# Softmax sums spread by one product and inverted as a full tile, with norms, masks and weight conversions in another order

**Profile.** One profiled execution on the slowest core, in us unless ns is written; L12 is line 12 of the kernel. 1 busy time (PEld: TensorE's weight loads), 2 busy tenths in 40 slices (PEclk: granted clock), 3 DMA queues, 4 the chain that ended last, 5 costly groups with the idle time before them and its releaser, 6 DMA issues. The chain is left out here.

```text
span 2320.8 us, 38328 instructions
## 1 busy us (share of the span) xinstructions
PE 2082.9 (90%) x12243; PEld 1637.1 (71%) x12280; DVE 1439.6 (62%) x2997; ACT 1129.7 (49%) x1606; POOL 666.3 (29%) x654
## 2 busy tenths in 40 slices
PE   4488989769999997588999988899999999999997
PEld 3255655445555554477988877798889888998887
DVE  7755666436555654357666655567676767676674
ACT  5366666446565653232222233455465645564554
POOL 4154654443131310434687700001000010001001
PEclk9799999869999998798999999999999999999998
DMA  2333434410000000941547559999899989999863
GB/s 100 96 109 123 152 111 158 141 45 10 19 28 0 0 1 19 277 136 50 177 150 223 172 213 390 375 364 364 349 379 376 377 342 366 377 378 361 349 258 119
DMA packets 160128, 466.06 MB, mean 201 GB/s; under 512 B 23779, under 2 KB 94178, under 8 KB 130736
## 3 DMA queue, kind: packets, MB, share of 16 engines
q1 hardware_dynamic: 153040, 457.95, 52.8%
q0 software_dynamic: 7008, 7.18, 1.7%
HBM read 379.65 MB, written 87.56 MB: 201 GB/s over the span
## 5 line engine op out<-in xcount | busy, mean ns | idle before, releaser
L1834 PE MATMUL psum<-k_w,k_basis_h 128*128 128x256 f32 (+1 forms) x3040 | 638.5, 308 | 16.8 <-DVE k_basis_l L1911 16.7
L1834 PEld LDWEIGHTS psum<-k_w,k_basis_h 128*128 128x128 f32 x3040 | 495.0, 192 | 49.8 <-DVE k_basis_l L1911 19.1
L1834 PE MATMUL psum<-k_w,k_basis_l 128*128 128x256 f32 (+1 forms) x1520 | 464.6, 306 | 0.0
L1803 ACT ACTIVATE k_square<-k_a,marks 128x1024 f32<-128x1024 f32 x152 | 173.7, 1143 | 387.6 <-DVE k_a L1930 298.0
L1781 POOL DMA_INDIRECT out<-k_Y,k_token x38 | 69.5, 1830 | 907.5 <-DVE k_Y L1978 820.3
L1834 PEld LDWEIGHTS psum<-k_w,k_basis_l 128*128 128x128 f32 x1520 | 292.0, 192 | 12.2
L1911 DVE SCALAR_TENSOR_TENSOR k_basis_l<-k_square,k_basis_h 128x1024 fp32r<-128x1024 f32 x228 | 279.5, 1226 | 7.8
L801 DVE CUSTOM_DVE_ANT_0 psum<-psum,x_mask_bias 128x512 f32<-128x512 f32 x256 | 176.0, 704 | 144.0 <-PE psum L571 133.8
L1806 ACT ACTIVATE k_square<-k_square 128x1024 f32<-128x1024 f32 x228 | 241.9, 1061 | 7.2
L804 DVE TENSOR_REDUCE s_neg_max<-psum 128x1 f32<-128x512 f32 x256 | 168.0, 686 | 103.8 <-PE psum L571 103.5
L1540 ACT ACTIVATE m_hidden<-psum,m_b 128x512 f32<-128x512 f32 x128 | 88.0, 688 | 292.8 <-PE psum L1482 276.4
(11 more groups left out here) (306 smaller groups left out, 4029.3 us busy)
## 6 DMA issues: line engine op xcount, KB each, us to landing
k_w<-w_split SPq DMA_DIRECT2D x152, 1024.0 KB, 8.2
first_w<-w_split SPq DMA_DIRECT2D x38, 2048.0 KB, 7.9
k_w<-w_split SPq DMA_DIRECT2D x38, 2048.0 KB, 10.4
c_raw<-in_kan_sl_W SPq DMA_DIRECT2D x128, 256.0 KB, 3.7
w_split<-c_high SPq DMA_DIRECT2D x128, 256.0 KB, 2.5
w_split<-c_low SPq DMA_DIRECT2D x128, 256.0 KB, 2.9
listed<-d_blank SPq DMA_DIRECT2D x1, 8712.0 KB, 35.1
first_taken<-listed SPq DMA_DIRECT2D x19, 264.0 KB, 2.8
```

The costliest lines, as they stand in the source:

```text
L1803: ins = act.activation(s, a1[:], ACT.Tanh, bias=const["grid"][:, u:u + 1])
L1834: ins = pe.matmul(o, x[:, r, q, at], w[:, part, q, :], start=(first and q == 0 and i == 0 and opens), stop=(last and q == 3 and i == 2), s ...
```

**Old kernel.**

| what | value |
|---|---|
| median of 3 runs | 2316.0 us (2313.36 to 2317.31) |
| profiled execution: time, span | 2322.61 us, 2320.8 us |
| busy in the span | PE 90%, DVE 62%, ACT 49%, POOL 29% |
| 58 to 116 us (first attention, start) | PE 28.5 of 58 us busy, granted clock 0.74 |
| 232 to 290 us (first attention, steady) | PE 54.9 of 58 us busy, DVE 39.5, clock 1.00 |
| 464 to 522 us (second attention, start) | PE 39.1 of 58 us busy, clock 0.67 |
| 928 to 986 us (MLP stage, start) | PE 33.3 of 58 us busy, clock 0.74, DMA 0.99 |

**Computes.**

```python
x = x + attn(layernorm(x))              # x: 4 x 512 x 256, 16 heads of 16; attn normalises again
x = x + xattn(layernorm(x), ctx, mask)  # keys and values from ctx, masked scores
x = x + ffn(layernorm(x))               # router softmax, top 2 of 8, experts summed by share

# both attentions, per batch and head
scores = q @ k.T / 4                    # 512 x 512
att = softmax(scores)                   # row maximum, exponential, division by the row's sum
out = concat(att @ v) @ w_out + b_out
# ffn
w = top2(softmax(x @ gate_W)), divided by its own sum
mlp[e] = gelu(x @ W1[e] + b1[e]) @ W2[e] + b2[e]
kan[e] = basis(LN(basis(LN(x)) @ sl_W0[e])) @ sl_W1[e] + ...
```

**Change tried.**

`SUM` and `R` become one item `N`: one product of a fixed 128x128 matrix (`spread`) with `OT` writes each head's sum to all 32 rows of that head; VectorE takes the reciprocal of the whole 128x512 tile and multiplies. `N` is the last of unit 2 in a batch's first group, and of unit 5 in the other groups. All norms of the later batches of the first attention move into `prepare`. In the second attention's `prepare`, ScalarE's conversion of `wo`, its wait for the biases, and GpSimd's mask conversions and low part of `wq` come later. In the MLP stage GpSimd splits half of the first `W1` before `low_part(0)`, calls `low_part(b)` ahead of the weight cuts of that turn, and spreads these cuts over three turns, not four; `make_blank` follows the first norm.

```diff
         if not first:
-            put(2, "SUM", -1 if g == 0 else 0, (g - 1) % HG, late=True)
-            put(4, "R", -1 if g == 0 else 0, (g - 1) % HG)
+            put(2 if g == 0 else 5, "N", -1 if g == 0 else 0, (g - 1) % HG, late=True)
...
-    END = [("SUM", 0, HG - 1), ("R", 0, HG - 1), ("OUT", 0, 0), ("OUT", 0, 1)]
+    END = [("N", 0, HG - 1), ("OUT", 0, 0), ("OUT", 0, 1)]
...
     # GpSimd, prepare
                     low_weights(pool, 0)
-                    low_weights(pool, 1)
+                    if not cross:
+                        low_weights(pool, 1)
                     for i, item in enumerate(prologue):
                         n = (0, i)
                         if item[0] in ("T", "K", "Q"):
                             low_part(item, 0, n)
                         if cross and item == ("T", 0, KC - 1):
+                            low_weights(pool, 1)
+                        if cross and item == ("K", 0, 0):
                             pool.wait_ge(mask_in, 16)
                             convert_mask(0, 0)
                             convert_mask(0, 1)
...
     # TensorE
-                    elif kind == "SUM":
+                    elif kind == "N":
                         pe.wait_ge(o_out, b * HG + i + 1)
-                        for t in range(TT):
-                            ins = pe.matmul(out[:, 4 * t:4 * t + 4], OT[:, i % 2, t * P:(t + 1) * P],
-                                            const["pick_sums"], start=True, stop=True)
-                    elif kind == "R":
-                        for back in (1, 2):
-                            wait_read(pe, (n[0], n[1] - back))
-                        for t in range(TT):
-                            ins = pe.matmul(out[:, t * P:(t + 1) * P], inv_rows[:, t].rearrange("p j d -> p (j d)"),
-                                            ident, start=True, stop=True)
+                        ins = pe.matmul(out, const["spread"], OT[:, i % 2, :], start=True, stop=True)
...
     # ScalarE, prepare
-                    high_weights(act)
+                    for i in range(3):
+                        high_weights(act, i)
+                    if not cross:
+                        mark_keys(act)
+                        act.wait_ge(small_in, SMALL)
                     for i, item in enumerate(prologue):
                         n = (0, i)
+                        if cross and item == ("K", 0, 0):
+                            act.wait_ge(small_in, SMALL)
+                            act.wait_ge(bias_scaled, 1)
                         read_item(item, 0, n)
+                        if item == ("Q", 0, 0):
+                            high_weights(act, 3)
...
     # VectorE
-                    elif kind == "SUM":
-                        dve.reciprocal(inv_sums[:].rearrange("p t j -> p (t j)"), src[:, 0:4 * TT]).then_inc(inverted, 1)
+                    elif kind == "N":
+                        o = OT[:, i % 2, :]
+                        dve.wait_ge(norm_step, b * (2 * HG) + 2 * i + 2)
+                        dve.reciprocal(inv_rows[:], src).then_inc(inverted, 1)
                         dve.wait_ge(inverted, b * HG + i + 1)
-                        ins = dve.tensor_copy(inv_rows[:], inv_sums[:].unsqueeze(3).to_broadcast([P, TT, 4, PAD]))
-                    elif kind == "R":
-                        o = OT[:, i % 2, :]
-                        ins = dve.tensor_tensor(o, o, src, ALU.mult)
+                        ins = dve.tensor_tensor(o, o, inv_rows[:], ALU.mult)
...
     # VectorE, prepare and step
-                        norms_of(dve, settled_stats, range(TT, 2 * TT), scratch)
+                        scratch = OT[:].rearrange("p i (t d) -> p (i t) d", d=D)
+                        norms_of(dve, Count(dve, stats_step, stats_steps[0]), range(TT, NT), scratch)
...
                     for u, (early, late) in enumerate(items(g, first, last)):
-                        if not cross and first and u in (2, 4):
-                            norms_of(dve, settled_stats, range((u // 2 + 1) * TT, (u // 2 + 2) * TT), scratch)
...
     # MLP stage, GpSimd: split_weights(0) now splits FC // 2 chunks of W1, calls router.low_part(pool, 0), then the rest
                 split_weights(0)
                 for b in range(1, B):
-                    for n in range((b - 1) * split.each // B, b * split.each // B):
+                    router.low_part(pool, b)
+                    for n in range((b - 1) * split.each // (B - 1), b * split.each // (B - 1)):
                         split.cut(pool, 0, n)
-                    router.low_part(pool, b)
-                for n in range((B - 1) * split.each // B, split.each):
-                    split.cut(pool, 0, n)
...
     # MLP stage, VectorE
-                dispatch.make_blank(dve)
                 statistics = router.statistics_of_x(dve)
                 router.vector(dve, 0, Count(dve, router.step))["norm"]()
+                dispatch.make_blank(dve)
...
     # constants
+    spread = np.zeros((P, P), np.float32)
+    for j in range(4):
+        spread[j * PAD + HD, j * PAD:(j + 1) * PAD] = 1
```

More of the change, by code:

```diff
@@ L179, in attention @@
         OT = sb("OT", [P, 2, S])
-        inv_sums, inv_rows = sb("inv_sums", [P, TT, 4]), sb("inv_rows", [P, TT, 4, PAD])
+        inv_rows = sb("inv_rows", [P, S])
         OT_h, OT_l = sb("OT_h", [P, HG, S], F32R), sb("OT_l", [P, HG, S], F32R)
@@ L190, in attention @@
         new_stats = sem("new_stats")
+        stats_steps = []
         item_ready, item_read = sem("item_ready"), [sem("item_read_0"), sem("item_read_1")]
@@ L282, in load, with normalise_first @@
                 one(X[:, TT:NT, :], x_rows[:, TT:NT, :], x_rest_in)
-        def normalise_first(dve, settled):
+        def normalise_first(dve):
+            settled = Count(dve, stats_step)
             if cross:
@@ L293, in normalise_first @@
             settled.settle()
+            stats_steps.append(settled.n)
             if cross:
@@ L299, in normalise_first, with high_weights, mark_keys @@
                 dve.wait_ge(cleared, 1)
[L301 to L305, removed]
-            act.wait_ge(const_in, 48)
[L307 to L314, removed]
+        def high_weights(act, i):
+            if i in (0, 3):
+                act.wait_ge(wo_in if i else weights_in, 16)
+            act.copy(weights[i][0][:], wide[i]).then_inc(w_high, 1)
+        def mark_keys(act):
+            act.wait_ge(const_in, 48)
+            for j in range(4):
+                rows = KT[96:P, :, :].rearrange("p (g j) s -> p g j s", j=4)[:, :, j, :]
+                act.copy(rows, const["select_max"][96:P, j:j + 1].unsqueeze(2).to_broadcast([32, HG, S])
+                         ).then_inc(marked, 1)
         def low_weights(pool, i):
@@ L457, in step @@
                 def step(b, g, n, first, last):
+                    values = (n[0], n[1] - 3)
                     for u, (early, late) in enumerate(items(g, first, last)):
@@ L467, in step @@
                         if u == 5 and g == 3 and not last:
+                            wait_read(pool, values)
                             for v in range(3):
@@ L474, in step @@
                         for item in early + late:
-                            if item[0] == "R":
+                            if item[0] == "N":
                                 split_weighted(b + item[1], item[2], n)
@@ L483, in _ @@
                 n = sections(pool, prepare, step)
-                split_weighted(B - 1, HG - 1, next_item(n))
+                split_weighted(B - 1, HG - 1, n)
                 pool.wait_ge(norm_step, 2 * HG * B + 2)
@@ L742, in read_item @@
                     b = b + ahead
-                    if kind not in ("V", "MT", "SUM", "R", "OUT"):
+                    if kind not in ("V", "MT", "N", "OUT"):
                         return
@@ L812, in maximum @@
                                           ALU.subtract).then_inc(max_split, 1)
-                scratch = OT[:].rearrange("p i (t d) -> p (i t) d", d=D)
-                settled_stats = Count(dve, stats_step)
                 def prepare():
-                    normalise_first(dve, settled_stats)
+                    normalise_first(dve)
                     if not cross:
                         dve.wait_ge(x_rest_in, 16)
-                        norms_of(dve, settled_stats, range(TT, 2 * TT), scratch)
+                        scratch = OT[:].rearrange("p i (t d) -> p (i t) d", d=D)
+                        norms_of(dve, Count(dve, stats_step, stats_steps[0]), range(TT, NT), scratch)
                     for s in range(SCORES):
@@ L1435, in split_weights, with split_chunk @@
                 def split_weights(e):
+                    done = e * 2 * FC
+                    def split_chunk(i, f):
+                        nonlocal done
+                        hi, lo, ready, used = (
+                            (w1_h[:, f].rearrange("p c n -> p (c n)"), w1_l[:, f].rearrange("p c n -> p (c n)"),
```

(40 more changed lines are left out.)

**Estimate beforehand.** TensorE was taken as the limit in steady attention groups, but idle at stage starts. Gains of 23 + 15 + 6 less losses of 25 and 3 gave 16 us gained: 2300 us, 8 in 10 between 2260 and 2336.

**After the run.** Run time went up by 1.6%.

The kernel became 1.6 per cent slower: 2352.2 us (median of 4 runs, 2348.4 to 2354.1) against 2316.1 us, a ratio of 1.0155 with a 95% interval of 1.0138 to 1.0173. The prediction said 2300 us, faster, between 2260 and 2336 us.

A forecast was written before the change was run, and what follows sets the result against it.

The forecast's parts named there:

- The gains of the moves: Idle time removed: about 23 us at the first attention's start, 15 us in the MLP stage, 6 us at the second attention's start.
- The length of the reciprocal: On VectorE, a fixed part of about 0.15 us plus some 6.5 ns per element, about 3.5 us for 512 elements.
- The places where it would be felt: Second item after it needs its bank; layer norm group's transposes wait beyond 3.1 us; a batch's first group delays unit 3's maxima.
- The size of the stall: In the attention groups, 1.6 us per group, net 0.8 us lost, 25 us over some 30 groups.
- The saving of one product for two: Inside the groups, products of 0.95 and 1.05 us go, one of estimated 0.9 us comes: about 0.8 us saved per group.
- the two ends: A loss of 3 us at the two ends, counted beside the 25 us lost over the groups.
- its strongest rival: Stall felt whole in the groups, 3 us each, net 2.2: 66 us lost against 44 gained, 2341 us; slower overall had 0.28.

**Why the prediction was wrong.**

**The main cause.** The kernel became 36 us slower because the reciprocal of 128x512 keeps VectorE for 3.36 us in each of the 32 groups of four heads, and TensorE, which has to wait for results that stand behind it, waits out most of it. With a pass of 0.69 us in the reciprocal's place, everything else kept, the kernel took 2253 us instead of 2352 us: 99 us, or 3.1 us per group for 2.67 us less on VectorE. Against it stand 51 us gained by the moves: with the old two items put back and all moves kept, the kernel took 2265 us against 2316 us. 51 us gained and 87 us lost are the 36 us.

**The gains of the moves: right.** The prediction expected 23 us at the first attention's start, 15 us in the MLP stage and 6 us at the second attention's start, 44 us in all; 51 us were measured. By the starts of the same instructions in the traces before and after it was 25.5 us, 14 us with the way into that stage, and 7 us. TensorE's waits of 16.7 and 11.4 us between the first maxima went, for one of 5.3 us in the prologue, and the first maxima came 5 us later, as predicted; ScalarE's wait of 19.2 us in the MLP stage became 3.3 us. The moves were run only together, so what each single one is worth inside a stage is not shown.

**The length of the reciprocal: right.** From 0.25 us for 16 elements the prediction made some 6.5 ns per element and 3.5 us for 512 (its own numbers, 0.10 us over 16 elements, give 6.25 ns); it took 3.36 us, (3.357 - 0.257) / 496 = 6.25 ns per element. The Trainium skill, "VectorE: DVE Perf Modes", section "First, the fixed hardware budget", says that a reciprocal is an iterative divide with a repeat count of 8. Read as eight cycles per element at the 0.96 GHz of the same page's "Specifications", that would be, as an estimate, 512 x 8 / 0.96 GHz = 4.27 us; the measured 3.36 us decides, about six such cycles per element.

**The places where it would be felt: right.** The trace shows each of them in the first attention: the layer norm's last tiles stand behind the reciprocal (5.2 us of wait instead of 3.1), the second item after the new one waits for its bank (2.6 and 2.2 us), and in a batch's first group the next maxima wait (2.9 us). In the second attention the waits are 3.6, 2.6 and 1.9 us for the bank and 2.6 us for maxima.

**The size of the stall: the step that failed.** The prediction counted 1.6 us of stall per group for a reciprocal of 3.5 us, net 0.8 us after the saving on products and 25 us in all, and gave no reason why the rest of the reciprocal should be hidden. With the short pass in the reciprocal's place the groups became 3.2 us shorter in the first attention (24.9 to 21.7 us) and 3.0 us in the second (26.8 to 23.8 us): the stall is about twice what was counted. Against the same kernel with the old two items the groups lost 2.9 and 3.0 us net, 88 us over the 30 intervals between groups. VectorE stands idle for some 40% of these stretches, but what counts is whether TensorE has something else to wait for, and before the change it had only 29 us of idle time in 332 us of the first attention's groups, about 2 us per group. The longest piece, the 3.1 us ahead of the layer norm's transposes, was a wait for VectorE itself, which a longer operation on VectorE lengthens and does not fill. Only in each attention's last batch, where no next batch is prepared, was the reciprocal felt with 0 to 1.7 us in the last three groups. The prediction had named the full stall, 3 us per group and 2341 us, as its strongest rival; that is what came, and the kernel came out 11 us above even that.

**The saving of one product for two: too large.** The prediction counted 0.8 us per group. The kernel with the new item and the short pass had groups of 21.7 and 23.8 us, with the old two items 22.0 and 23.8 us: 0.3 us in one attention, nothing in the other. The new product took 1.1 us where 0.9 us was estimated; why the old two cost so little was not examined. The 3 us for the two ends came out right: with the old items put back, the stretches behind the two attentions took 2.8 us less.

**The clock: not counted.** The prediction's sum has no term for it. In the first attention, behind three of the four waits of a batch, TensorE's products run at the lower level of its clock, 1.2 instead of 2.4 GHz: four transposes that took 0.66 us took 1.11 us, and the granted clock of the groups fell from 0.97 to 0.92 there and from 0.99 to 0.95 in the second attention. Filling these waits with products that nothing reads brought the clock back to 0.97 and 0.99 and gave 10 us. That is a net number: the 18 groups of the first three batches whose waits were filled became 19 us shorter, of 63 us that they had lost against the short pass, and in the last batch, where the same products met no such wait, they cost 8 us. So the clock takes 1.0 us per group of the 3.5 us lost there, and the length of the reciprocal the rest. The Trainium skill, "TensorE: Matmul & The Clock Gate", section "HAM oscillation — how this bites in real kernels", describes the like pattern, there with a DMA wait in every turn of a loop and cold products behind each. The trace agrees for waits on VectorE, by the 1.11 us above, and here it is the smaller part of the loss.

**What stays open.** With the sums copied out of PSUM first, so that the bank is free before the reciprocal, the kernel took 2348.9 us, 3 us less. By groups it did more: one group of the second attention went from 31.1 to 26.1 us, the fourth group of the first attention from 25.9 to 23.1 us, and others grew by 0.5 us and more, as VectorE worked 0.7 us longer; in two groups VectorE also paused for 3.7 and 3.85 us without a cause in the profile, which took some 11 us of the profiled execution. So both the bank and VectorE's order carry the stall, the order in five of eight kinds of groups. The cause of the pauses is not known. Whether the same reciprocal, cut into pieces between the maxima, would hide in VectorE's idle time was not tried.

**What to carry to other kernels.**

That an engine is idle 40% of the time does not make room for one operation of 3 us on it, if another engine, in order, needs its results all along: price such an operation at its full length per turn, and the slower clock behind the wait on top, unless the trace shows that the other engine waits at that very place for something else. A wait for the engine that gets the operation is no such room. A small tile that is inverted first and spread afterwards (0.25 + 0.43 us on VectorE, two short products) was cheaper than one product that spreads first and an inversion of the whole tile (3.36 us). When a change bundles moves with a new operation, add them up by stretch; gains of 51 us, most of them in the starts, hid behind a loss of 87 us in the loop. And look at the groups one by one: a net gain of 10 us was 19 us gained in some groups and 8 us lost in others.

**What the runs showed of the hardware that had not been expected.**

A reciprocal on VectorE runs at 6.25 ns per element and partition: 0.257 us for 128x16 and 3.357 us for 128x512, both read from PSUM, and 3.353 us for 128x512 from SBUF, where a scale-and-add of the same tile from PSUM takes 0.69 us. 21 products that nothing reads, 5.46 us long and put into a wait of 5.24 us, kept TensorE's granted clock at 1.00 in that group, where it had been 0.84 (0.94 in the two others of its kind), and cost no time there: 0.35 us of the wait was left behind them. Not every wait of 2 to 3 us lowered the clock: in the first attention it stayed at 1.00 behind one of 2.62 us and fell behind one of 2.23 us.
